# Routing mark rows beside the routed rows, a scatter of gated results in the expert pass, plain loads in the last pass of the mixture

## The chip, the cores and the metric

One Trainium2 chip, one of its cores. The time is the device time of one launch in microseconds, the median of the runs of a kernel. The kernel before took 3118.34 us (three runs, 3116.02 to 3123.04).

## The reference, cut to what matters

An audio tower of two layers over 32 sequences; after the first step each has 384 rows (tokens) of 192 features, 12288 tokens in all. What the change touches is the mixture of experts of layer 0 and the quantisation of layer 1's input, which needs one maximum over all tokens:

```python
def _L0_ffn_ref(x, router_w, w_gate, w_up, w_down, ws_gate, ws_up, ws_down, sg_w, sg_b):
    probs = jax.nn.softmax(x @ router_w, axis=-1)
    gates, idx = jax.lax.top_k(probs, 2)                      # 2 of 8 experts for each token
    gates = gates / jnp.sum(gates, axis=-1, keepdims=True)
    dense_g = jnp.sum(jax.nn.one_hot(idx, 8) * gates[..., None], axis=-2)
    g = jax.nn.silu(jnp.einsum('bsd,edh->bseh', x, w_gate))
    u = jnp.einsum('bsd,edh->bseh', x, w_up)
    expert_out = jnp.einsum('bseh,ehd->bsed', g * u, w_down)
    routed = jnp.einsum('bse,bsed->bsd', dense_g, expert_out)
    shared = jax.nn.silu(x @ ws_gate) * (x @ ws_up) @ ws_down
    alpha = jax.nn.sigmoid(x @ sg_w + sg_b)
    return alpha * shared + (1.0 - alpha) * routed
# ...
h = h + _L0_ffn_ref(_layernorm(h), ...)
# layer 1: xq = fake_quant_sym8(_layernorm(h)), scale = max(abs(x)) / 127 over the whole tensor
```

## The kernel before, in words

The program is one launch of four stages that follow one another; between two stages all engines meet. Each engine has its own instruction stream, written out by hand with semaphores; nothing reorders it. SP issues the plain and the transposing DMAs, POOL the indirect ones (128 rows each, one row for each partition, by an index column in SBUF).

**Front stage** (a step for each sequence b, 29.7 us, software-pipelined: attention of b+2 and b+3, router of b+1, shared expert of b). The router gives for each token two positions, `pos_i` (DVE, `positions`, L1078), in eight expert regions of `xg_dram` ("routed_x_scratch"). POOL's `scatter` (L585) then sends the token rows there, six indirect DMAs of 128 rows for a sequence (3 row groups by 2 choices, L594). POOL's `keep` (L596) copies the positions and the gates `gw2` (DVE, `gate_weights`, L1094) into buffers that live to the last pass. POOL's order in a step is `split_rows`, `front_rstd(b+3,0)`, `scatter`, `keep`, `front_rstd(b+2,1)`, `front_rstd(b+2,2)`; the last gives the reciprocal deviation (L581, L583) for which DVE's `normalise` (L958) of the next step waits.

**Expert pass**: DVE works out a table of 56 tiles of 512 rows (L1341 to L1374), then the moves from positions to result rows (L1380 to L1385). SP writes a blank tile behind each expert's rows (L1235), then for each tile loads 512 routed rows transposed (`load_rows`, L1224) and stores 512 result rows to `yg_dram` ("routed_y_scratch", `store_rows`, L1228). For each tile PE computes gate and up (`gates`, L1268), ACT the silu (L1302, L1304), DVE the product (`hidden`, L1392, L1394), PE the down projection (`down`, L1280), and ACT copies it out of PSUM (`copy_rows`, L1310, one instruction) into one of two `y_tile` buffers. POOL has nothing to do in it beyond three memsets. PE's order is gates of tile j+1, down of tile j, gates of j+2, and so on, and there is one PSUM area for down: down of j+1 waits for the copy of j.

**Last pass of the mixture**: for each sequence c, POOL's `gather` (L1446, L1447, L1453) copies positions and gates and fetches the two result rows of each token by six indirect DMAs; SP loads the base (`base_scratch`: residual and shared expert). DVE's `combine` (L1485, L1490) multiplies by the gates and adds, takes the statistics (L1495, L1502); POOL's `last_norm` (L1458 to L1464) makes the reciprocal deviation; DVE's `largest` (L1508, L1512, L1515) normalises and keeps the largest absolute value; SP stores h3 (L1425). Two parities of all buffers alternate.

**Layer 1** follows with its scale (`allmax`, L1759) and is not touched.

Of the kernel before, what the change touches and what calls it, by code (L numbers as in the profile page):

```python
# [5 lines left out]
ALU = mybir.AluOpType  # L6
# [11 lines left out]
P = 128  # L18
HALF = 64
NT = 3  # L20
# [35 lines left out]
K_TILE = K_CAP + E0  # L56
# [52 lines left out]
def tower(nc, x, w_a, w_b, we_a, we_b, w_down_e, wq_a, wq_b, w_down0, w_out1, w_o, consts, params, out):  # L109
# [8 lines left out]
    xg_dram = nc.dram_tensor("routed_x_scratch", (E0 * CAPR, XW), F16).ap()  # L118
    yg_dram = nc.dram_tensor("routed_y_scratch", (NTILE * TILE, D), F32).ap()
# [4 lines left out]
    with ctx:  # L124
# [85 lines left out]
        gw2 = sb("gw2", [P, NT, 2])  # L210
# [7 lines left out]
        pos_kept = sb("pos_kept", [P, B * NT, 2])  # L218
        row_kept = sb("row_kept", [P, B * NT, 2], U32)
        beyond = sb("beyond", [P, B * NT, 2])  # L220
        moved = sb("moved", [P, B * NT, 2])
        gate_kept = sb("gate_kept", [P, B * NT, 2])
# [58 lines left out]
        nothing = att[:].rearrange("p t n -> p (t n)").bitcast(F16)[:, 0:4 * XW].rearrange("p (k c) -> p k c", c=XW)  # L281
# [8 lines left out]
        final = sb("final", [P, 1])  # L290
        which = sb("which", [P, NTAB])
# [9 lines left out]
        at_i = [sb("at_even", [P, NT, 2], U32), sb("at_odd", [P, NT, 2], U32)]  # L301
        gate_c = [sb("gate_even", [P, NT, 2]), sb("gate_odd", [P, NT, 2])]
# [70 lines left out]
        s_prep = sig("prepared", 16)  # L373

        with nc.Block() as block:
# [8 lines left out]
            def _(dve):  # L384
# [7 lines left out]
                nc.vector.memset(everyone[:], 1.0).then_inc(s_prep.sem, 1)  # L392

            @block.gpsimd
            def _(pool):
                for padded in (xs, xsT_b, qd, kd, hnT_b):
                    nc.gpsimd.memset(padded[:], 0.0).then_inc(s_prep.sem, 1)
                nc.gpsimd.memset(ones[:], 1.0).then_inc(s_prep.sem, 1)
                nc.gpsimd.memset(neghalf[:], -0.5).then_inc(s_prep.sem, 1)
# [58 lines left out]
        kept = sig("kept", 2)  # L458
# [22 lines left out]
        with nc.Block() as block:  # L481
            @block.sync
            def _(sp):
# [70 lines left out]
                step(0, 0)  # L554
                with sp.Fori(1, TAIL, 2) as b:
# [4 lines left out]
                sp.wait_ge(base_stored.sem, base_stored.nth(B - 1))  # L560

            @block.gpsimd
            def _(pool):
# [32 lines left out]
                def keep(b, p):  # L596
                    pool.wait_ge(gate_step.sem, gate_step.nth(b))
                    stand(pool)
                    nc.gpsimd.tensor_copy(pos_kept[:, bass.ds(b * NT, NT), :], pos_i[p][:]).then_inc(kept.sem, 1)
                    nc.gpsimd.tensor_copy(gate_kept[:, bass.ds(b * NT, NT), :], gw2[:]).then_inc(kept.sem, 1)  # L600

                def step(b, p):
# [4 lines left out]
                    if live(b):  # L607
                        scatter(b, p)
                        keep(b, p)
# [1759 lines left out]
```

## Time and profile before

| | us |
|---|---|
| median of the runs | 3118.34 |
| the profiled execution, its own time | 3122.04 |
| its span | 3120.2 |
| front stage | 7.2 to 1064 |
| expert pass: table and blanks, then 56 tiles | 1065 to 1094.7, 1094.7 to 1429.4 |
| last pass of the mixture | 1430 to 1784.8 |
| layer 1 | 1790.7 to the end |

| engine | busy us | share of the span |
|---|---|---|
| PE | 2508.0 | 80% |
| DVE | 2057.6 | 66% |
| ACT | 1341.9 | 43% |
| POOL | 963.9 | 31% |

Windows over the span give each engine's busy time in one stage; the timeline gives single instructions in order with the idle time before each and what ended it; groups of instructions give mean durations.

### The profile page before, as it was taken

To read this page: it belongs to the slowest core of one execution; us is meant where nothing else is said; L and a number is where in the kernel's file an instruction comes from. 1 tells how busy PE (TensorE), PEld (TensorE's weight loads), DVE (VectorE), ACT (ScalarE), POOL (GpSimd) and SP (SyncE) were. 2 spreads that over 40 slices of the span, in tenths; PEclk is the share of its full clock that TensorE was granted. 3 is DMA by queue.
4 is the path that set the end of the run, shared out by engine and by line. 5 is a ranking of instruction groups with operands and counts; after the bars stand their busy time and mean duration, and the time that the engine had idled before them with its cause. 6 is when DMAs were issued, how large, how long until landed. Compare 5 with 4: busy or idle time off the path is not lost. (4 is left out here: it accounts for less than half of the span.)

```text
span 3120.2 us, 60471 instructions
## 1 busy us (share of the span) xinstructions
PE 2508.0 (80%) x17032; PEld 1625.7 (52%) x17033; DVE 2057.6 (66%) x5894; ACT 1341.9 (43%) x2567; POOL 963.9 (31%) x1657
## 2 busy tenths in 40 slices
PE   4799999999999599992000038999999999999998
PEld 3677778777877466771000003444444444444554
DVE  4788788877887422223444447777777777777883
ACT  3434343434433133330000007666666666666664
POOL 0334343434434200004777622222222222222210
PEclk8899999999999899996555559999999999999999
DMA  3222222222222245553333312222222222222210
GB/s 126 80 74 83 70 84 72 80 76 76 81 71 84 93 124 136 136 133 110 106 106 109 91 54 76 73 71 70 70 71 71 70 70 71 72 70 70 70 51 20
DMA packets 339666, 258.90 MB, mean 83 GB/s; under 512 B 150080, under 2 KB 303200, under 8 KB 339360
## 3 DMA queue, kind: packets, MB, share of 16 engines
q1 hardware_dynamic: 321056, 219.44, 24.4%
q0 software_dynamic: 18432, 37.77, 3.8%
q14 instruction: 150, 1.23, 0.1%
q8 instruction: 28, 0.46, 0.1%
HBM read 105.23 MB, written 120.42 MB: 72 GB/s over the span
## 5 line engine op out<-in xcount | busy, mean ns | idle before, releaser
L2029 ACT ACTIVATE big<-ps,cst 128x384 int32<-128x384 f32 x1152 | 604.9, 577 | 275.3 <-PE ps L1841 272.9
L2137 DVE TENSOR_REDUCE negmax<-ps 128x1 f32<-128x384 f32 x1152 | 583.5, 548 | 153.1 <-PE ps L1819 114.4
L337 PE MATMUL ps<-ffx,wa_hi 128*128 128x384 f16 x1152 | 376.7, 328 | 2.3 <-DVE ffx L2189 1.5
L1785 PE MATMUL ps<-id,qnat 128*128 128x128 f16 x192 | 17.2, 229 | 384.8 <-DVE qnat L2121 384.1
L1855 PE MATMUL ps<-big 128*32 128x384 f32 x2304 | 250.6, 507 | 0.4 <-ACT big L2029 0.4
L1785 PEld LDWEIGHTS ps<-id,qnat 128*128 128x128 f16 x192 | 11.4, 101 | 404.6 <-DVE qnat L2121 384.4
L751 PE MATMUL ps<-wdown,gu 128*128 128x192 f32 x1152 | 203.0, 327 | 1.8 <-DVE pos_odd L1092 1.1
L887 ACT ACTIVATE silu<-ps 128x384 f32<-128x384 f32 x192 | 94.3, 491 | 245.7 <-PE ps L337 245.4
L1722 POOL TENSOR_SCALAR nmf<-negmax 128x24 f32<-128x24 f32 x64 | 16.9, 264 | 580.0 <-DVE negmax L2137 580.0
L751 PEld LDWEIGHTS ps<-wdown,gu 128*128 128x128 f32 x1152 | 189.3, 191 | 2.4 <-issue 1.2
L337 PE MATMUL ps<-ffx,wb_lo 128*128 128x384 f16 x576 | 187.8, 326 | 0.0
L337 PE MATMUL ps<-ffx,wb_hi 128*128 128x384 f16 x576 | 187.7, 326 | 0.0
L337 PE MATMUL ps<-ffx,wa_lo 128*128 128x384 f16 x576 | 187.7, 326 | 0.0
L337 PEld LDWEIGHTS ps<-ffx,wa_hi 128*128 128x128 f16 x1152 | 112.1, 97 | 139.2 <-issue 80.8
L1819 PE MATMUL ps<-stacks 48*128 48x384 f16 x576 | 166.4, 342 | 20.5 <-DMA stacks<-parts_scratch 13.8
L1819 PE MATMUL ps<-gu 48*128 48x384 f16 x576 | 165.0, 337 | 17.6 <-DVE negmax L2137 17.5
L1392 DVE TENSOR_TENSOR gu<-ps,stacks 128x512 f32<-128x512 f32 x56 | 38.7, 692 | 207.4 <-PE ps L1268 207.4
L1841 PE MATMUL ps<-stacks 64*128 64x384 f16 x576 | 160.9, 335 | 17.1 <-ACT big L2029 12.1
L1841 PE MATMUL ps<-gu 64*128 64x384 f16 x576 | 157.2, 331 | 14.5 <-ACT big L2029 13.8
L581 POOL TENSOR_SCALAR var<-mv 128x3 f32<-128x3 f32 x96 | 23.0, 239 | 456.9 <-DVE mv L952 456.9
L2083 ACT ACT_TABLE_LOAD x1 | 1.3, 1283 | 364.0 <-PEq L1586 364.0
L1280 PE MATMUL ps<-wdown_e,gu 128*128 x896 | 154.9, 326 | 1.7 <-issue 1.7
(347 smaller groups left out, 6272.6 us busy)
## 6 DMA issues: line engine op xcount, KB each, us to landing
h_scratch<-h SPq DMA_DIRECT2D x48, 288.0 KB, 2.1
routed_y_scratch<-hid SPq DMA_DIRECT2D x28, 384.0 KB, 2.5
routed_y_scratch<-att SPq DMA_DIRECT2D x28, 384.0 KB, 2.6
h2r<-h_scratch SPq DMA_DIRECT2D x32, 288.0 KB, 3.0
base_scratch<-h SPq DMA_DIRECT2D x32, 288.0 KB
big<-base_scratch SPq DMA_DIRECT2D x32, 288.0 KB, 3.2
h_even<-h_scratch SPq DMA_DIRECT2D x32, 288.0 KB, 2.8
parts_scratch<-decay SPq DMA_DIRECT2D x96, 96.0 KB, 1.7
```

Of the source, the lines that this page charges most:

```text
L337: last = nc.tensor.matmul(out_, w, a, start=i == 0, stop=i == len(terms) - 1)
L581: nc.gpsimd.tensor_scalar(vars_[n][:], mvs[n][:, :, 1], 1e-5, None, ALU.add).then_inc(ln_rstd[n].sem, 1)
L751: last = nc.tensor.matmul(D3[:, t, 0:D], gu[:, j, cols(t)], wdown0[:, j, :], start=j == 0, stop=j == HS0 - 1)
L887: nc.scalar.activation(silu[:, i % 2, :], G[i % 2][:, 0:N], ACT.Silu).then_inc(silu_ready.sem, 1)
L1280: last = nc.tensor.matmul(Y4[:, t, 0:D], h_tile[p][j][:, cols(t)], wdown_e[:, bass.ds(e + j, 1), :], start=j == 0, stop=j == 1)
L1392: nc.vector.tensor_tensor(h_tile[p][0], UT[p], s_tile[p][0], ALU.mult).then_inc(hid1_ready.sem, 1)
L1785: last = nc.tensor.transpose(Q16[q][:, c * N + t * P:c * N + (t + 1) * P], qnat[:, t, c * P:(c + 1) * P], id16[:])
L1819: nc.tensor.matmul(S[n % 2], st_[r, h // 2, cols(s % NT)], st_[r, NG + h // 2, :], start=True, stop=True).then_inc(s_psum.sem, 1)
L1841: nc.tensor.matmul(T[n % 2], st_[r, NG + h // 2, cols(s % NT)], st_[r, h // 2, :], start=True, stop=True).then_inc(sT_psum.sem, 1)
L1855: last = nc.tensor.matmul(ct[k * 32:k * 32 + 32], v1[par_][m][:, at:at + 2 * DH], pT[(4 * s + k) % 12].bitcast(F32), start=m == 0, stop=m ...
L2029: nc.scalar.activation(pT[n % 12], T[n % 2], ACT.Relu, scale=LOG2E * BITS, bias=cst[:, K_QSC:K_QSC + 1]).then_inc(p_ready.sem, 1)
L2137: nc.vector.tensor_reduce(negmax[:, s % NT, h % 2, h // 2:h // 2 + 1], S[n % 2], AX.X, ALU.max, negate=True).then_inc(max_ready.sem, 1)
```

## The change

Each routed row gets a companion of two floats, a mark: the row of the result array to which its result belongs (2 × token + choice) and its gate. The marks go by six further indirect DMAs for a sequence into `mark_dram`. In the expert pass SP loads the marks of a tile in place of storing results, ACT multiplies by the gate as it copies out of PSUM (four instructions in place of one), and POOL sends the rows to the tokens' places by four indirect DMAs of 128 rows for each tile. Unused rows carry marks that point behind the tokens' rows. The last pass loads results by one plain DMA for a sequence; its adds lie on POOL and DVE, ACT subtracts the mean, and the maximum is taken per row before the scaling. Eight more blank tiles, and blank marks, are written by SP after the front stage's step 0.

```diff
+                for e in range(E0):                      # SP, front stage, after step(0, 0)
+                    r = slice(E0 * CAPR + e * TILE, E0 * CAPR + (e + 1) * TILE)
+                    sp.dma_start(xg_dram[r, :]..., nothing[:]).then_inc(blanked.sem, 16)
+                    sp.dma_start(mark_dram[r, :]..., nobody[:, E0 + e]).then_inc(blanked.sem, 16)
...
-                def keep(b, p):
+                def mark_rows(b, p):
+                    if live(b - 2):
+                        pool.wait_ge(marked.sem, marked.nth(b - 2))
+                    stand(pool)
+                    nc.gpsimd.tensor_scalar(mark[p][:, :, :, 0], mark[p][:, :, :, 0], float(4 * N), None,
+                                            ALU.add).then_inc(own_ready.sem, 1)
+                    pool.wait_ge(own_ready.sem, own_ready.nth(b))
                     pool.wait_ge(gate_step.sem, gate_step.nth(b))
+                    if live(b - 1):
+                        pool.wait_ge(marked.sem, marked.nth(b - 1))
                     stand(pool)
-                    nc.gpsimd.tensor_copy(pos_kept[:, bass.ds(b * NT, NT), :], pos_i[p][:]).then_inc(kept.sem, 1)
-                    nc.gpsimd.tensor_copy(gate_kept[:, bass.ds(b * NT, NT), :], gw2[:]).then_inc(kept.sem, 1)
+                    for t in range(NT):
+                        for i in range(2):
+                            to = bass.IndirectOffsetOnAxis(ap=pos_i[p][:, t, i:i + 1], axis=0)
+                            nc.gpsimd.indirect_dma_start(mark_dram[:, :], to, mark[p][:, t, i, :], None).then_inc(marked.sem, 16)
...
                         scatter(b, p)
-                        keep(b, p)
                     if live(b + 2):
                         front_rstd(b + 2, 1)
+                    if live(b):
+                        mark_rows(b, p)
+                    if live(b + 2):
                         front_rstd(b + 2, 2)
...
-                def store_rows(k, p):                    # SP, expert pass
-                    sp.wait_ge(y_ready.sem, y_ready.nth(k, p + 1))
-                    sp.dma_start(yg_dram..., y_tile[p]).then_inc(y_stored[p].sem, 16)
+                def load_marks(k, p):
+                    if not isinstance(k, int) or k >= 1:
+                        sp.wait_ge(y_ready.sem, y_ready.nth(k - 1, p + 1))
+                        sp.wait_ge(owner_ready.sem, owner_ready.nth(k - 1, p + 1))
+                    sp.dma_start(mark_tile[p][:], mark_dram[bass.ds(at, TILE), :]...).then_inc(mark_landed[p].sem, 16)
...
+                def send_rows(k, p):                     # POOL, expert pass
+                    pool.wait_ge(mark_landed[p].sem, mark_landed[p].nth(k))
+                    if not isinstance(k, int) or k >= 1:
+                        pool.wait_ge(y_sent[p].sem, y_sent[p].nth(k - 1))
+                    nc.gpsimd.tensor_copy(owner[p][:], mark_tile[p][:, :, 0]).then_inc(owner_ready.sem, 1)
+                    pool.wait_ge(owner_ready.sem, owner_ready.nth(k, p + 1))
+                    pool.wait_ge(y_ready.sem, y_ready.nth(k, p + 1))
+                    for c in range(4):
+                        to = bass.IndirectOffsetOnAxis(ap=owner[p][:, c:c + 1], axis=0)
+                        nc.gpsimd.indirect_dma_start(yt_dram[:, :], to, y_tile[p][:, c, :], None).then_inc(y_sent[p].sem, 16)
...
                 def copy_rows(k, p):                     # ACT
                     act.wait_ge(y_psum.sem, y_psum.nth(k, p + 1))
+                    act.wait_ge(mark_landed[p].sem, mark_landed[p].nth(k))
                     if not isinstance(k, int) or k >= 1:
-                        act.wait_ge(y_stored[p].sem, y_stored[p].nth(k - 1))
-                    nc.scalar.activation(y_tile[p], Y4[:, :, 0:D], ACT.Copy).then_inc(y_ready.sem, 1)
+                        act.wait_ge(y_sent[p].sem, y_sent[p].nth(k - 1))
+                    for c in range(4):
+                        last = nc.scalar.activation(y_tile[p][:, c, :], Y4[:, c, 0:D], ACT.Copy, scale=mark_tile[p][:, c, 1:2])
+                    last.then_inc(y_ready.sem, 1)
...
-                    nc.vector.tensor_tensor(h_tile[p][0], UT[p], s_tile[p][0], ALU.mult).then_inc(hid1_ready.sem, 1)
+                    nc.vector.tensor_tensor(fourth(h_tile[p][0]), by_token(UT[p]), by_token(s_tile[p][0]), ALU.mult).then_inc(hid1_ready.sem, 1)
...
+                def load_parts(c, k, p):                 # SP, last pass
+                    if later(k):
                         sp.wait_ge(h3_ready.sem, h3_ready.nth(c - 2))
                     sp.dma_start(base_in[p], base_dram[c]).then_inc(base_landed[p].sem, 16)
+                    sp.dma_start(y_two[p], y_rows[c]).then_inc(y_landed[p].sem, 16)
...
-                def gather(c, k, p):                     # POOL: two copies, six indirect DMAs
+                def add_base(c, k, p):
+                    pool.wait_ge(base_landed[p].sem, base_landed[p].nth(k))
+                    pool.wait_ge(y_landed[p].sem, y_landed[p].nth(k))
+                    nc.gpsimd.tensor_tensor(part_sum[p], base_in[p], y_two[p][:, :, 0, :], ALU.add).then_inc(part_ready.sem, 1)
...
+                def centre(c, k, p):                     # ACT: h3 minus its mean, per row
+                    act.wait_ge(ln3_stat.sem, ln3_stat.nth(c))
...
                 def combine(c, k, p):                    # DVE
+                    nc.vector.tensor_tensor(h3_out[p][:], part_sum[p], y_two[p][:, :, 1, :], ALU.add).then_inc(h3_ready.sem, 1)
...
+                def row_maxima(c, p):                    # DVE: one reduction of 128x576 to 128x3, two 128x3 steps
```

The table in DVE loses two instructions and gains two, and DVE's moves of the kept positions (L1380 to L1385) go. DVE's preparation before the front stage gains 20 small instructions, POOL's one memset.

## Rows read from the trace of the kernel before

**Rows 1.** Windows: length; busy PE, PEld, DVE, ACT, POOL; clock; DMA share; GB/s.

```profile
600.00:1050.00 450.00, 433.59 (x3116) 352.37 (x3114) 348.57 (x1241) 177.50 (x343) 186.57 (x271) 1.00 0.26 80
1077.00:1089.00 12.00, 0.00 (x0) 0.00 (x0) 3.89 (x12) 0.00 (x0) 0.00 (x0) 0.50 0.78 263
1105.00:1405.00 300.00, 299.99 (x1594) 210.27 (x1593) 70.67 (x102) 102.70 (x154) 0.00 (x0) 1.00 0.52 135
1441.00:1785.00 344.00, 0.00 (x0) 0.00 (x0) 166.70 (x543) 0.00 (x0) 250.62 (x373) 0.50 0.36 106
```

**Rows 2.** Timeline of one sequence of the last pass: start, us, engine, line.

```profile
1602.24 0.33 POOL L1446 COPY at_even<-row_kept 128x6 uint32 x1
...
1603.74 1.20 POOL L1453 DMA_INDIRECT big<-routed_y_scratch,at_even  x1 [0.84 <-POOL gate_even L1447]
...
1610.25 0.95 POOL L1453 DMA_INDIRECT big<-routed_y_scratch,at_even  x1 [0.30 <-issue]
1611.23 0.27 POOL L1458 TENSOR_SCALAR var<-mv_odd 128x3 f32<-128x3 f32 x1
...
1613.04 1.08 DVE L1485 SCALAR_TENSOR_TENSOR h<-big,gate_even 128x192 f32<-128x192 f32 x3 [5.50 <-DMA big<-routed_y_scratch,at_even]
1613.14 0.37 POOL L1446 COPY at_odd<-row_kept 128x6 uint32 x1
```

**Rows 3.** Groups by line, from 1100 to 1780 us: busy us, mean ns, idle before.

```profile
L1392 DVE TENSOR_TENSOR gu<-ps,stacks 128x512 f32<-128x512 f32 x55 | 38.0, 692 | 189.4 <-PE ps L1268 189.4
...
L1310 ACT ACTIVATE att<-ps 128x768 f32<-128x768 f32 x28 | 22.7, 812 | 60.2 <-PE ps L1280 60.2
...
L1512 DVE TENSOR_REDUCE absmax<-xn 128x1 f32<-128x576 f32 x30 | 22.6, 753 | 1.0
```

**Rows 4.** One line of the front stage, POOL: minimum, median, maximum in ns.

```profile
L573 POOL TENSOR_TENSOR xh_even<-xn,xh_even x16: 911/914/917, 82.6 to 999.6; 128x384 f16<-128x384 f32 x16
```

**Rows 5.** Timeline of the expert pass: stores of tiles 2 and 4.

```profile
1118.91 0.39 SPq L1228 DMA_DIRECT2D routed_y_scratch<-hid  x1
1130.58 0.39 SPq L1228 DMA_DIRECT2D routed_y_scratch<-hid  x1
```

**Rows 6.** Timeline of POOL in one step of the front stage.

```profile
599.72 0.88 POOL L583 TENSOR_TENSOR rstd<-var,neghalf 128x3 f32<-128x3 f32 x1
609.45 1.12 POOL L594 DMA_INDIRECT routed_x_scratch<-xh_even,pos_even  x1 [0.18 <-issue]
...
619.33 0.90 POOL L583 TENSOR_TENSOR rstd<-var,neghalf 128x3 f32<-128x3 f32 x1
629.11 0.23 POOL L581 TENSOR_SCALAR var<-mv 128x3 f32<-128x3 f32 x1 [8.88 <-DVE mv L952]
```

**Rows 7.** The same step, DVE: the consumer of that reciprocal deviation.

```profile
602.15 0.93 DVE L958 TENSOR_SCALAR xn<-h,mv,rstd 128x192 f32<-128x192 f32 x3
```

**Rows 8.** Timeline of SP: step 1 of the front stage, and the blanks.

```profile
141.32 0.37 SPq L501 DMA_DIRECT2D h2r<-h_scratch  x1
...
1076.85 9.75 SPq L1235 DMA_DIRECT2D routed_x_scratch<-att  x8
1089.65 1.47 SPq L1224 DMA_TRANSPOSE silu<-routed_x_scratch  x1
```

**Rows 9.** Timeline at the ends of the expert pass and of the last pass.

```profile
1106.91 0.40 SPq L1228 DMA_DIRECT2D routed_y_scratch<-hid  x1
1426.91 0.37 SPq L1228 DMA_DIRECT2D routed_y_scratch<-att  x1
1784.68 0.16 DVE L1515 TENSOR_TENSOR absmax<-absmax 128x1 f32<-128x1 f32 x1
```

**Rows 10.** Issues by line: tile, count, KB each, median us to landing.

```profile
big<-routed_y_scratch,at_even POOLq DMA_INDIRECT x96, 2.6
big<-base_scratch SPq DMA_DIRECT2D x32, 288.0 KB, 3.2
wdown_e<-w_down_e SPq DMA_DIRECT2D x1, 1536.0 KB, 12.8
```

More of the change, by code:

```diff
@@ L217, in tower @@
         filled = sb("filled", [P, E0])
[L218 to L222, printed above, removed]
+        mark = [sb("mark_even", [P, NT, 2, 2]), sb("mark_odd", [P, NT, 2, 2])]
+        nothing = sb("nothing", [P, 4, XW], F16)
+        nobody = sb("nobody", [P, 2 * E0, 4, 2])
         silu = sb("silu", [P, 2, N])
@@ L289, in tower @@
         shift = sb("shift", [P, E0])
-        final = sb("final", [P, 1])
-        which = sb("which", [P, NTAB])
+        mark_tile = [sb("mark_tile_even", [P, 4, 2]), sb("mark_tile_odd", [P, 4, 2])]
+        owner = [sb("owner_even", [P, 4], U32), sb("owner_odd", [P, 4], U32)]
         expert = sb("expert", [P, NTAB])
@@ L300, in tower @@
         h3_out = [h3, ho]
-        at_i = [sb("at_even", [P, NT, 2], U32), sb("at_odd", [P, NT, 2], U32)]
-        gate_c = [sb("gate_even", [P, NT, 2]), sb("gate_odd", [P, NT, 2])]
+        part_sum = [big[:, 3456 + p * 576:3456 + (p + 1) * 576].rearrange("p (t n) -> p t n", t=NT) for p in range(2)]
+        centred = [big[:, 4608 + p * 576:4608 + (p + 1) * 576].rearrange("p (t n) -> p t n", t=NT) for p in range(2)]
+        minus = [sb("minus_even", [P, NT]), sb("minus_odd", [P, NT])]
+        largest = sb("largest", [P, 2, NT])
         st3 = [sb("st3_even", [P, NT, 6]), sb("st3_odd", [P, NT, 6])]
@@ L392, in _ @@
                 nc.vector.memset(everyone[:], 1.0).then_inc(s_prep.sem, 1)
+                nc.vector.memset(largest[:], 0.0).then_inc(s_prep.sem, 1)
+                for p in range(2):
+                    nc.vector.tensor_scalar(mark[p][:, :, :, 0], cst[:, K_OWN:K_OWN + 2 * NT].rearrange("p (t i) -> p t i", i=2),
+                                            float(2 * N * (p - 2)), None, ALU.add).then_inc(s_prep.sem, 1)
+                for e in range(2 * E0):
+                    last = nc.vector.tensor_scalar(nobody[:, e, :, 0], cst[:, K_NONE:K_NONE + 4], float(2 * B * N + e * TILE),
+                                                   None, ALU.add)
+                last.then_inc(s_prep.sem, 1)
+                nc.vector.memset(nobody[:, :, :, 1], 0.0).then_inc(s_prep.sem, 1)
             @block.gpsimd
@@ L398, in _ @@
                 nc.gpsimd.memset(ones[:], 1.0).then_inc(s_prep.sem, 1)
+                nc.gpsimd.memset(nothing[:], 0.0).then_inc(s_prep.sem, 1)
                 nc.gpsimd.memset(neghalf[:], -0.5).then_inc(s_prep.sem, 1)
@@ L457, in tower @@
         gate_step = sig("gate_step", 5)
-        kept = sig("kept", 2)
+        own_ready = sig("own_ready")
+        marked = sig("marked", 2 * NT * 16)
+        blanked = sig("blanked", 4 * E0 * 16)
         g_psum = sig("g_psum", HS0)
@@ L1413, in tower, with later @@
         stat_kept = sig("stat_kept", 2)
+        def later(k):
+            return not isinstance(k, int) or k >= 1
         with nc.Block() as block:
@@ L1497, in combine @@
                     dve.wait_ge(ln3_stat.sem, ln3_stat.nth(c, 1))
-                    if not isinstance(k, int) or k >= 1:
+                    if later(k):
                         dve.wait_ge(stat_kept.sem, stat_kept.nth(c - 2))
@@ L1519, in _ @@
                 combine(1, 0, 1)
-                largest(0, 0)
+                row_maxima(0, 0)
                 with dve.Fori(1, B // 2) as k:
```

196 lines of the change are left out of this document (98 added, 98 removed).

## The prediction

> **What bounds the kernel now.** I read the windows by stage first, because one share over the whole span hides four different limits [rows 1]. In the front stage PE is busy 433.6 of 450 us: PE bounds it, DVE has a fifth left, POOL more than half. In the expert pass PE is busy all the time at full clock and POOL does nothing. In the last pass PE and ACT are at rest, DVE is busy half the time, DMA at 0.36; POOL leads with 250.6 of 344 us, and the timeline shows that it is the bound in truth [rows 2]: each sequence costs 613.14 − 602.24 = 10.9 us of POOL's order without a hole (two copies, six indirect DMAs from 1603.74 to 1611.20 = 7.46 us, the norm), and DVE waits 5.5 us for the sixth of them. 32 times 10.9 is 349 of the pass's 355 us (1430.0 to 1784.8) [rows 9]. Layer 1 is not touched.
>
> So the change takes indirect DMAs off a stage that is bound by them (6 × 32 = 192) and puts 4 × 56 = 224 into the expert pass, which has an idle POOL but a full PE, and 192 more into the front stage, where POOL must find room.
>
> **Last pass.** What remains for POOL: the add of 128x576. Its price comes from POOL's subtraction of 384 columns, 0.914 us [rows 4], so by columns at most 1.37 us for 576; I take 1.3. The norm takes 1613.14 − 1611.23 = 1.9 us [rows 2]. Sum 3.3 us with gaps. DVE is busy 5.3 us a sequence today (166.7 us in 344/10.9 sequences) [rows 1]; the two gated sums (1.08 us each [rows 2]) and the normalising (about 1.0) go, one add as wide as the reduction (0.75 [rows 3]) and a tiny step come, with gaps 3.4 us. ACT about 1.6 us. DMA becomes the largest: 288 KB base, 576 KB results, 288 KB stored are 1.18 MB; at 263 GB/s, the highest rate in the trace [rows 1], 4.5 us. The loop of one parity (two issues 0.9, fixed latency 1.9 which is the 3.2 us of a 288 KB load [rows 10] less its 1.1 us of transfer, 864 KB in 3.4, adds 1.3 and 0.8, gaps 0.3) takes 8.6 us for two sequences, under 9.0 of transfers. I take 4.8 us a sequence, a little over the transfers, since the two loops cannot mesh perfectly. Bounds: 4.0 (transfers hidden, the engines' own order decides) and 6.5, when the rate is what the big weight load shows with others beside it (1536 KB in 12.8 us is 123 GB/s; with the two 576 KB weights in flight, some 210) [rows 10], say 180 GB/s. First result after 7.4 us, then 31 × 4.8, a tail of 3.5: 160 us for 355. **−195 us** (bounds −220 and −142).
>
> The Trainium skill ("DMA: Bandwidth & Descriptors", Measured) gives 341 GB/s for a 1 MB transfer. By that the transfers of a sequence would be an estimated 3.5 us and the pass would run at the lower bound of 4.0, some 25 us less in the sum. This case's trace shows 263 at most, so the trace decides.
>
> **Expert pass, tiles.** PE's pace is (1130.58 − 1118.91)/2 = 5.84 us a tile [rows 5]. POOL's new order for a tile: a copy to integers, 0.2 us, the gap after a copy whose result is the index, 0.84, then four indirect DMAs: 1.20 + 3 × (0.30 + 0.95) = 4.95 [rows 2], 0.1 to the next: 6.1 us. The front stage's scatter, 1.12 us for its first [rows 6], costs nearly the same. That is more than 5.84, so **POOL becomes the bound by 0.26 us a tile**. Is there a longer loop? A y buffer is free when its rows have landed, 2.6 us after the last issue [rows 10]; the copy then takes four ACT instructions, about 1.5 us in place of 0.8 [rows 3]; the other buffer is being sent meanwhile for 6.1 us, so 2 us are spare. The mark load (4 KB) lies some 12 us ahead of its use. SP has one more value to read for each tile but 2 to 3 us free. DVE's product writes in columns 512 bytes apart; it is 0.7 us [rows 3] twice in 5.84 with 2.8 us spare before PE needs it, so up to three times slower costs nothing. Count: the first y is ready at 1106.9 + 0.7, then 56 × 6.1 − 1.1, landing 2.6: 1450.7, where the last store landed at 1426.9 + 2.5 = 1429.4 [rows 9]. **+21 us**. Bounds: +7 if the gap of 0.84 is really 0.18 as before the front stage's scatter [rows 6], when PE stays the bound and only the tail (four issues behind the last copy) remains; +78 if each tile takes 7.1.
>
> **Expert pass, start.** Blanks: eight issues 1.34 us apart, the loads start at 1089.65 [rows 8]. Eight mark blanks go between, of some 0.45 us each (an issue lasts 0.37, the gap after it is small) [rows 8]: **+4 us** (0 to +10). The table keeps its length, and the moves of kept positions ran after it, beside the blanks: nothing.
>
> **Front stage, marks.** POOL's hole lies between 620.23, the end of the second norm, and 629.11, the statistics of the third [rows 6]: 8.88 us. The marks need an add 0.27, a gap 0.2 to 0.84, six DMAs 7.46: done at 628.2 to 628.9. They fit, with 0.2 to 0.9 us left, and behind them the consumer on DVE runs at 602.15 where the deviation was ready at 600.60, 1.5 us later [rows 6, 7]. The two copies that go were not in the way. **0 us**; lower bound 0, since PE leads, upper +15 (half a microsecond in 30 steps). The duration of an indirect DMA with rows of 8 bytes stands in no row; with the pause between, 1.25 us holds for 768-byte rows, 128 in number each time [rows 2], so I take the number of rows as what costs.
>
> The Trainium skill ("DMA: Bandwidth & Descriptors", Specifications) says that below 512 B a transfer is a read-modify-write. That speaks against marks of 8 bytes; it concerns the landing, for which POOL waits a whole step of 29.7 us later. No row here shows such a write from POOL; it is taken up in the slower rival.
>
> **Once each.** Step 1 of the front stage: 16 more issues at 0.45 us are 7 us of SP, with 3.1 MB that take 12 us at 263 GB/s. The load of h2, issued at 141.32 [rows 8], falls behind them all, landing some 10 us later, and DVE's `shared_base` stands first in line for it: +4 (0 to +12). Start: 20 small DVE instructions, about +2.
>
> **Sum** against the profiled execution, 3122.04 = span 3120.2 + 1.8: −195 + 21 + 4 + 0 + 4 + 2 = −164, so 2958; that execution lies 3.7 above the median of the runs, so I say 2956.
>
> **Rivals.**
> - *PE keeps the expert pass.* The gap of 0.84 appears only where POOL has just written the index itself; if it is due to something else, 14 us less: 2942. For it: 0.18 at the scatters. Against: there the index comes from DVE. Chance 0.18.
> - *The last pass is slower in its transfers* (6.5 us a sequence, loops that collide, 180 GB/s): +53: 3009. For it: the loop of a parity is nearly as long as the transfers, and POOL's order (norm of c−1 behind the add of c) ties both. Chance 0.2.
> - *Sends are slower than counted.* If scattered rows land 5 us and more after issue beside the transposes (DMA 0.52 busy), or the loop over marks, owner and copy closes, a tile takes 7.1 us: +57: 3013 to 3035. Chance 0.12.
> - *Slower than before*: marks of 8 bytes hold POOL. An indirect DMA that takes 2.6 us in place of 1.26 makes six of them 15.6 us in a hole of 8.9; the third norm comes 6.9 us late, 1.5 of it is hidden, and 5.4 us in each of 30 steps are +162. It decides from 2.6 us for one; at 3.0 it gives about 3190. Against: neither direction nor content changed the duration so far. By the read-modify-write rule the chance would be larger, were it about issue. Chance 0.04.
> - *It does not do what it says*: POOL stays the bound of the last pass by its adds and norm near 10 us. Its remaining work is 3.3 us by rows. Chance 0.01.
>
> The forecast itself has 0.45. Range: the low end is 2956 with the last pass at 4.0 us and PE at 5.84: −25 − 14 = 2917. The high end takes in both slow rivals, one at a time, with the step-1 stall at its bound: 3040. That leaves out the slow tail, about 0.1 with misjudged sizes. A measurement of this kernel can tell about 0.2%, 6 us; all cases but the slower rival lie far on the faster side: faster 0.95, same 0.01, slower 0.04.
>
> **What would show it.** Windows of the last pass: DVE and POOL each busy over 60%, DMA share near 0.8, a sequence in about 4.8 us. In the expert pass: sends of a tile start 6.1 us apart, POOL without holes, PE just under full, clock still 1.00. In the front stage: marks end before the third norm's statistics, step still 29.7 us. SP's blanks about 1.8 us a pair. The forecast is wrong if POOL's gap differs, if mark DMAs last over 1.5 us, or if the last pass shows DVE waiting for loads over 2 us a sequence.

## The result and the profile after

The changed kernel takes 2884.9 us (2881.7 to 2885.6) where the kernel before took 3117.2 in the same session: a ratio of 0.925, with a 95% interval of 0.924 to 0.927. The forecast was 2956 with a range of 2917 to 3040. The direction was right, the gain 68 us larger than the sum gave, 32 us below the low end.

The windows of the changed kernel, beside [rows 1]. Columns: length; busy PE, PEld, DVE, ACT, POOL; clock; DMA share; GB/s.

```profile
600.00:1050.00 450.00, 440.31 (x3155) 357.13 (x3154) 347.04 (x1236) 178.69 (x343) 279.24 (x350) 1.00 0.31 79
1105.00:1405.00 300.00, 300.00 (x1596) 211.10 (x1595) 109.11 (x104) 124.64 (x307) 207.56 (x256) 1.00 0.54 135
1450.00:1585.00 135.00, 0.00 (x0) 0.00 (x0) 109.64 (x319) 43.19 (x128) 99.04 (x159) 0.50 0.86 267
```

The third line is the last pass. DVE's share went from 0.48 to 0.81, DMA's from 0.36 to 0.86, and the rate is now 267 GB/s. In the second line POOL has taken over 0.69 of the expert pass while PE is still busy all the time. The first line holds a surprise: PE is busier in a front stage that got nothing from the change but more work for POOL.

To find where 237.4 us of span went (3120.2 to 2882.8), I cut both traces at the same four events. The bounds of each stage are read from timelines; the last column is what the prediction said.

| stage, from and to | before | after | difference | predicted |
|---|---|---|---|---|
| front stage (start to the meeting before the table) | 1065.1 | 1056.3 | −8.8 | +6 |
| table and expert pass (to the last pass's first load) | 364.9 | 386.7 | +21.8 | +25 |
| last pass (to layer 1's start) | 360.9 | 143.0 | −217.9 | −195 |
| layer 1, which the diff doesn't touch | 1329.3 | 1296.7 | −32.6 | 0 |

So two stages gave 47 us that no step of the sum had in it, one of them without a changed line. That is the larger part of the miss and was tested first.

In the last pass, a timeline of POOL in the changed kernel, two sequences (against [rows 2]):

```profile
1500.88 1.40 POOL L1501 TENSOR_TENSOR big<-big 128x576 f32<-128x576 f32 x1 [0.68 <-DMA big<-routed_y_scratch]
1502.25 0.24 POOL L1506 TENSOR_SCALAR var<-mv_even 128x3 f32<-128x3 f32 x1
1502.57 1.46 POOL L1508 TENSOR_TENSOR inv_even<-var,neghalf 128x3 f32<-128x3 f32 x1
1504.30 0.19 POOL L1511 COPY stat<-mv_even 128x6 f32 x1 [0.26 <-POOL inv_even L1508]
1504.42 0.19 POOL L1512 COPY rstd<-inv_even 128x3 f32 x1
1506.67 1.40 POOL L1501 TENSOR_TENSOR big<-big 128x576 f32<-128x576 f32 x1 [2.06 <-DMA big<-routed_y_scratch]
```

The six indirect DMAs are gone, and what POOL waits for is the plain load. The pace shows in the stores of h in SP's timeline, the even sequences, 28 sequences apart:

```profile
1458.78 0.35 SPq L1482 DMA_DIRECT2D h_scratch<-h  x1
...
1576.67 0.35 SPq L1482 DMA_DIRECT2D h_scratch<-h  x1
```

117.9 / 28 = 4.2 us a sequence, where it was 10.9.

In the expert pass, POOL and ACT for one tile (timelines, changed kernel):

```profile
1304.84 0.98 POOL L1298 DMA_INDIRECT routed_y_scratch<-hid,owner_even  x1 [0.84 <-POOL owner_even L1292]
1306.13 0.96 POOL L1298 DMA_INDIRECT routed_y_scratch<-hid,owner_even  x1 [0.31 <-issue]
1307.39 0.96 POOL L1298 DMA_INDIRECT routed_y_scratch<-hid,owner_even  x1 [0.30 <-issue]
1308.66 0.96 POOL L1298 DMA_INDIRECT routed_y_scratch<-hid,owner_even  x1 [0.31 <-issue]
1309.62 0.20 POOL L1292 CAST owner_odd<-mark_tile_odd 128x4 uint32<-128x4 f32 x1
1310.67 0.98 POOL L1298 DMA_INDIRECT routed_y_scratch<-att,owner_odd  x1 [0.84 <-POOL owner_odd L1292]
```
```profile
1300.81 1.36 ACT L1363 ACTIVATE hid<-ps,mark_tile_even 128x192 f32<-128x192 f32 x4 [2.15 <-PE ps L1331]
...
1306.67 1.36 ACT L1363 ACTIVATE att<-ps,mark_tile_odd 128x192 f32<-128x192 f32 x4 [2.17 <-PE ps L1331]
```

POOL has no hole, and a tile takes 1310.67 − 1304.84 = 5.83 us there and 1306.67 − 1300.81 = 5.86 at ACT: the 5.84 of [rows 5].

### The profile page after: what moved, and what is told of

Same layout as the page of the kernel before. It is cut to its first block and busy times, and to the rows that moved or that the text cites. A ratio compares the mean times of both kernels' runs of the same rounds, so it can differ in the third digit from the quotient of the medians.

```text
span 2882.8 us, 61511 instructions
## 1 busy us (share of the span) xinstructions
PE 2490.1 (86%) x17032; PEld 1620.7 (56%) x17033; DVE 2036.1 (71%) x5676; ACT 1406.9 (49%) x2863; POOL 1222.2 (42%) x1873
## 5 line engine op out<-in xcount | busy, mean ns | idle before, releaser
L1441 DVE TENSOR_TENSOR gu<-ps,stacks 128x512 f32<-128x512 f32 x56 | 58.8, 1051 | 199.3 <-PE ps L1319 199.3
L1331 PEld LDWEIGHTS ps<-wdown_e,gu 128*128 128x128 f32 x896 | 148.6, 190 | 10.6 <-issue 2.7
L1298 POOL DMA_INDIRECT routed_y_scratch<-hid,owner_even x112 | 108.4, 968 | 62.9 <-issue 27.5
L1144 DVE TENSOR_TENSOR gu<-ps,silu 128x384 f32<-128x384 f32 x192 | 106.3, 553 | 40.3 <-ACT silu L918 26.7
```

Of the source, the lines that this page charges most:

```text
L1144: nc.vector.tensor_tensor(gu[:, i, :], U[i % 2][:, 0:N], silu[:, i % 2, :], ALU.mult).then_inc(hid_ready.sem, 1)
L1298: nc.gpsimd.indirect_dma_start(yt_dram[:, :], to, y_tile[p][:, c, :], None).then_inc(y_sent[p].sem, 16)
L1331: last = nc.tensor.matmul(Y4[:, t, 0:D], h_tile[p][j][:, cols(t)], wdown_e[:, bass.ds(e + j, 1), :], start=j == 0, stop=j == 1)
```

## Experiment 1: the stages that nobody changed

Layer 1's step is the time between two of SP's stores of the output. Three stores in a row show it; first the kernel before, then the changed kernel:

```profile
2076.32 0.41 SPq L1610 DMA_DIRECT2D out<-ho  x1
2118.38 0.42 SPq L1610 DMA_DIRECT2D out<-ho  x1
2155.85 0.41 SPq L1610 DMA_DIRECT2D out<-ho  x1
```
```profile
1869.51 0.41 SPq L1670 DMA_DIRECT2D out<-ho  x1
1907.06 0.41 SPq L1670 DMA_DIRECT2D out<-ho  x1
1944.51 0.41 SPq L1670 DMA_DIRECT2D out<-ho  x1
```

Before, steps of 37.5 and of 39 to 42.1 us take turns; after, each is 37.5. The front stage is alike: 29.6 and 31.4 us before, 29.6 and 29.8 after. Each of these loops takes two steps a turn, so the long step comes once a turn. In it DVE stands still for a time with nothing that it waits for (its timeline, kernel before: two turns of the front stage, and one of layer 1):

```profile
204.16 0.56 DVE L1000 TENSOR_SCALAR qk_min<-ps 128x384 f32<-128x384 f32 x1 [2.91 <-issue]
...
265.69 0.56 DVE L1000 TENSOR_SCALAR qk_min<-ps 128x384 f32<-128x384 f32 x1 [3.49 <-issue]
...
2092.97 1.54 DVE L2137 TENSOR_REDUCE negmax<-ps 128x1 f32<-128x384 f32 x3 [2.37 <-issue]
```

And the queue that brings instructions moved more in the kernel before (its page, then the page of the changed kernel: packets, MB, share):

```profile
q14 instruction: 150, 1.23, 0.1%
```
```profile
q14 instruction: 33, 0.27, 0.0%
```

That is 117 packets of 8.2 KB more. Each of the two loops makes 13 turns, so it goes back to its start 12 times; in the steady part of both loops the trace of the kernel before has five such packets a turn, and the changed kernel has hardly any there. The trace's records of the branch at a loop's end show the stall itself: in the kernel before, DVE's next record begins 2.9 to 3.6 us after each of the 24 branches taken, in the changed kernel 0.3 to 0.4 us after it. My theory was that DVE's loops are fetched anew in each turn, depending on where they begin in DVE's stream of instructions, and that the change moved them by accident: in the built programs the front loop begins at DVE's instruction 302 before and 322 after, the loop of layer 1 at 1325 and 1305. It can be tested on the kernel before by adding instructions of no use ahead of the loop:

```diff
+        spare = sb("spare", [P, 128])
...
+                for n in range(20):
+                    nc.vector.memset(spare[:, n:n + 1], 0.0)
                 dve.wait_ge(s_const.sem, s_const.nth(0))
```

> The kernel before with 20 tiny memsets put on DVE ahead of its preparation, nothing else (the changed kernel has 20 more instructions there). Theory placement: every second step of the front stage and of layer 1 is long in the kernel before (31.4 for 29.6 us, 39 to 42 for 37.5) because DVE's loop body lies where it has to be read in again at each turn; 20 instructions further on the front loop lies as in the changed kernel. Then the front stage's steps are all 29.6 to 29.8 us and the front stage ends some 20 us earlier; instruction packets in the front stage fall from 71 to about 10. Layer 1 is moved by 20 too, and may stay slow: about 3098, or 3065 if it is cured as well. Theory content: the steps became shorter in the changed kernel because DVE no longer waits for POOL's copies of positions and gates (the kept waits). Then padding changes nothing: 3117 to 3119.

Measured: 3069.1 us against 3119.7, a ratio of 0.984 (0.982 to 0.986). **Twenty more instructions make the kernel before 50 us faster.** Its front steps are 29.6 and 29.8 us, layer 1's 37.5 each, and the queue moves 30 packets. The second kernel adds 88 more at the start of the last pass, ahead of layer 1's loop alone.

> As before it, and 88 further tiny memsets on DVE at the start of the last pass, where it waits 10 us for its first gather. Theory placement, with blocks of the size of one instruction packet (8 KB, 128 instructions by an estimate): layer 1's loop is moved by 108, which is where the changed kernel has it (20 earlier) up to a whole block. Both loops are cured: 3117 - 21 - 33 = 3063, all steps of layer 1 37.5 us. Theory content: 3117 to 3121.

Measured: 3067.8, ratio 0.984 (0.982 to 0.986), 31 packets: the first twenty had cured both loops. The third has 128 in place of the 20.

> The kernel before with 128 tiny memsets ahead of DVE's preparation. Theory placement with a period of one block of 128 instructions: everything lies as in the kernel before, so nothing is cured and the time is 3117 to 3121 (the memsets lie beside the load of the constants, up to 3 us). If only any shift helps, or a longer period holds, 3060 to 3098.

Measured: 3119.4, ratio 1.000 (0.999 to 1.001), and 151 packets. All of the gain is gone again, so what counts is the place and not how many there are, and the place comes round after **128 instructions** (a shorter period that divides 128, such as 64, would fit these runs as well). The fourth puts 108 in front of the changed kernel, which brings its front loop to 430, as far into such a period as 302.

> The changed kernel with 108 tiny memsets ahead of DVE's preparation, which puts its front loop back where the kernel before has it, up to a block of 128. Theory placement: the long steps come back in the front stage (31.4 us every second step), about 21 us, layer 1 unknown (0 or 33): 2906 or 2939. Theory content: 2885 to 2888.

Measured: 2947.1 (2939.7 to 2954.1), ratio 0.944 (0.943 to 0.946): 62 us slower than the changed kernel, where the expectation had 21 or 54. Its front loop stands still again, on the same line of the source (timeline of DVE, one turn apart):

```profile
600.58 0.56 DVE L1034 TENSOR_SCALAR qk_min<-ps 128x384 f32<-128x384 f32 x1 [4.14 <-issue]
...
663.09 0.56 DVE L1034 TENSOR_SCALAR qk_min<-ps 128x384 f32<-128x384 f32 x1 [4.47 <-issue]
```

and its page has

```profile
q14 instruction: 94, 0.77, 0.2%
```

By the records of the branches, the front loop takes 4.2 to 6.3 us for each of its 12 returns, and the loop of layer 1 takes 0.3 to 0.4, as in the changed kernel.

All starts that were run, as the remainder by 128:

| loop | slow at | clean at |
|---|---|---|
| front | 46 (before, the 128, the changed kernel with 108) | 66 (before with 20, changed kernel) |
| layer 1 | 45 (before, the 128) | 65, 25 (before with 20, with 20 + 88), 25 (changed kernel), 5 (changed kernel with 108) |

The Trainium skill ("Runtime: NRT & Kernel Launch", Instruction fetch mechanics) says that fetching ahead is sequential and that a taken branch whose target lies outside a window of two pages stalls until the target has been fetched. The trace agrees with the kind of stall: 2.4 to 4.5 us once a turn, and packets with it. It doesn't agree in size: the Trainium skill's blocks are 16 KiB or 256 instructions, while here the packets of this queue have 8.2 KB (those of a second one, q8, have 16.4) and the pattern comes back after 128. Not explained by these runs: why the front loop stands still for longer in the changed kernel with 108 (its front stage is 62 us longer in the profiled run, where in the kernel before the twenty instructions took off 20), why layer 1, whose branches are clean there, takes 7 us more all the same, and where between the remainders 25 and 65 the slow stretch begins and ends.

What it means for the comparison: with both kernels clean, the change is worth 3069.1 − 2884.9 = 184 us; the sum had 164. The other 48 us belong to where the loops of the kernel before happen to lie. With the changed kernel in the bad place it is 2947, inside the range.

## Experiment 2: what binds the last pass

The kernels from here on load the routed rows, and the front stage's rows, by plain DMAs in place of transposing ones; their numbers are not the reference's. The base of comparison is that alone:

```diff
-                    sp.dma_start_transpose(x_tile[p], xg_dram[bass.ds(at, TILE), :])
+                    sp.dma_start(x_tile[p]..., xg_dram[bass.ds(at, TILE), :].rearrange("(p k) c -> p k c", k=4))
```

> The base of the experiments that follow: the changed kernel whose two transposing loads (rows of a tile in the expert pass, rows of a sequence in the front stage) are plain loads of the same bytes, 4 and 3 rows to a partition. The matmuls then get rows that are not transposed, so the output is not the reference's; routing and all counts of instructions stay. Expected: PE still bounds the expert pass at 5.84 us a tile and the front stage at 29.7 us, the last pass and layer 1 as before them: 2878 to 2888, each stage within 5 us of the changed kernel. If the transposes cost something that the profile does not show, it is shorter.

Measured: 2883.6 (2880.0 to 2886.6), ratio 0.925 (0.924 to 0.927): the same as the changed kernel, so what follows is compared with it. The last pass had two candidates for its bound: transfers (share 0.86) and DVE (0.81). One kernel takes from the first, one from the second.

```diff
-                    sp.dma_start(y_two[p], y_rows[c])
+                    sp.dma_start(y_two[p][:, :, 0, :], y_rows[c][:, :, 0, :])
```

> The plain-load base whose last pass loads only the first choice's result row of each token and adds it twice (the second choice's results are left out of the output). The transfers of a sequence fall from 1.18 to 0.88 MB. Theory transfers: DMA at 0.86 busy and 267 GB/s sets the 4.25 us of a sequence; then it falls to 3.4 to 3.6 us, where DVE (3.4 us busy) takes over, and the time falls by 20 to 27 us under the base. Theory engines: DVE or the order of POOL and DVE sets it; then the time stays within 5 us of the base.

(The sum then adds the first choice's row twice.) Measured in two runs: 2864.0, ratio 0.919 (0.917 to 0.921), 20 us under the base. From its first load to layer 1's start the pass takes 123.1 us, where the base takes 143.9, and a sequence 3.6 us. The second leaves the load whole and takes DVE's row maximum over 8 of 192 columns:

```diff
-                    nc.vector.tensor_reduce(largest[:, 1, :], centred[p], AX.X, ALU.max,
+                    nc.vector.tensor_reduce(largest[:, 1, :], centred[p][:, :, 0:8], AX.X, ALU.max,
```

> The changed kernel with plain row loads (output not the reference's), and in the last pass the row maximum is taken over 8 of the 192 columns: DVE's reduction there falls from 0.75 to about 0.15 us, some 0.6 us a sequence. Theory 'the transfers bind the last pass': the pass keeps its 4.25 us a sequence and the time is 2879 to 2884. Rival 'DVE's order binds it' (it is busy 81% of the pass): 32 x 0.6 = 19 us less, 2865.

Measured: 2880.2 (2878.7 to 2882.0), ratio 0.923 (0.922 to 0.925), 3 us under the base. Windows of the pass, first the short maximum and then the base:

```profile
1450.00:1575.00 125.00, 0.00 (x0) 0.00 (x0) 83.06 (x292) 39.16 (x116) 92.68 (x146) 0.50 0.88 271
```
```profile
1450.00:1575.00 125.00, 0.00 (x0) 0.00 (x0) 103.02 (x292) 39.17 (x116) 90.55 (x147) 0.50 0.87 272
```

DVE has 20 us less to do, and the same 292 instructions in the same time at the same rate. **DVE does not bind the pass, the loads do**; an engine that is busy at 0.81 is not its bound. One thing is left open. SP issues the loads of a sequence as soon as the sum two sequences earlier is done (DVE's sum ends at 1509.05, the load is issued at 1509.21), so the loop of one parity, load, add, sum and load again, has no slack either, and half a load shortens that loop as well as the transfers. Whether the rate of the transfers or this loop through two buffers sets the 4.2 us was not tested; a third buffer would tell. The pass came out faster than predicted because 1.18 MB in 4.21 us is 280 GB/s over the steady part, above the 263 that was the best the trace of before had shown, and the loops of the two parities mesh without the 0.3 us that I had added.

## Experiment 3: who paces the expert pass

The prediction gave the tiles to POOL at 6.1 us. In the changed kernel POOL has no hole, yet the pace is PE's. The kernel below takes the copy to integers off POOL, and with it, so I thought, the gap of 0.84 behind it:

```diff
-                    nc.gpsimd.tensor_copy(owner[p][:], mark_tile[p][:, :, 0]).then_inc(owner_ready.sem, 1)
...
+                    nc.scalar.activation(owner[p][:], mark_tile[p][:, :, 0], ACT.Copy).then_inc(owner_ready.sem, 1)
                     for c in range(4):
```

> The plain-load base with the cast of the owners' column moved from POOL to ACT (one more small ACT instruction a tile, ahead of the four gated copies); output as the base's. It takes the 0.2 us cast and the 0.84 us gap behind it off POOL's 5.82 us a tile. Theory PE: PE's 5.84 us a tile is the bound of the expert pass, POOL only fits in. Then tiles stay 5.84 us, POOL gets holes of 0.5 to 0.8 us a tile, and the time is that of the base within 4 us. Theory POOL: POOL paces it, and tiles shorten. Theory gap: the 0.84 us stands only where POOL wrote the index itself; here it should be about 0.2.

Measured: 2880.5 (2879.2 to 2883.8), ratio 0.924 (0.923 to 0.926). Its timelines, ACT's gated copies of one tile and POOL's first send of that tile and of the next one of the same parity:

```profile
1300.69 1.34 ACT L1363 ACTIVATE att<-ps,mark_tile_odd 128x192 f32<-128x192 f32 x4
1302.83 0.97 POOL L1297 DMA_INDIRECT routed_y_scratch<-att,owner_odd  x1 [1.06 <-ACT att L1363]
...
1314.50 0.97 POOL L1297 DMA_INDIRECT routed_y_scratch<-att,owner_odd  x1 [1.06 <-ACT att L1363]
```

POOL's send before had ended at 1301.77, ACT's copies of y ended at 1302.03: POOL now does wait for y, and a tile still takes (1314.50 − 1302.83) / 2 = 5.84 us. PE is the pace. The third theory of the expectation fails: from the end of ACT's copies to the send it is 0.80 us again, although here ACT wrote the index and the data. So the gap does not depend on who wrote the index. The records of POOL's waits suggest what it does depend on: in the front stage of the changed kernel the wait ahead of a scatter is over at 604.66 and the scatter starts at 605.57, 0.91 us later, but POOL's norm runs until 605.39 in between, so only 0.18 us of it show. That is a reading of the records, not a test. In the changed kernel POOL's order has the same length: 0.20 + 0.84 + 0.98 + 3 × 1.26 = 5.80. The two are level, and POOL's copy costs only the tail: the last send starts 1.3 us earlier without it (1422.9 against 1424.2). The few us of the total are near what this comparison can tell.

## Experiment 4: the marks in the front stage

The prediction had them fit into POOL's hole with 0.2 to 0.9 us left. The changed kernel, POOL's timeline (against [rows 6]):

```profile
616.41 0.26 POOL L618 TENSOR_SCALAR mark_even<-mark_even 128x6 f32<-128x6 f32 x1
617.52 1.09 POOL L628 DMA_INDIRECT routed_mark_scratch<-mark_even,pos_even  x1 [0.85 <-POOL mark_even L618]
...
623.97 0.96 POOL L628 DMA_INDIRECT routed_mark_scratch<-mark_even,pos_even  x1 [0.30 <-issue]
625.23 0.24 POOL L599 TENSOR_SCALAR var<-mv 128x3 f32<-128x3 f32 x1 [0.29 <-DVE mv L983]
```

A DMA of 128 rows of 8 bytes takes POOL 0.96 us, as one with rows of 768 bytes does. They fit with 0.3 us to spare. Whether the hole was really full was tested by sending each mark twice, the first time to a spare array:

```diff
+                    for target in (spare_dram, mark_dram):
                         for t in range(NT):
                             for i in range(2):
```

> The changed kernel with plain row loads (output not the reference's), and each step of the front stage sends its six marks twice, first to a spare array: POOL gets six more indirect DMAs, 7.6 us, into a hole that was 8.9 us before the change and has about 0.3 us left in it. Theory 'the hole was full': the third norm comes 7.4 us later in each of 30 steps, of which 1.5 is hidden: 5.5 to 6 us a step, 3030 to 3080. Rival 'POOL has slack beyond that hole' (it is busy under half of the stage, so a late norm is made up elsewhere in the step): under 2945.

Measured: 3127.4 us (3123.5 to 3131.3), ratio 1.002 (1.001 to 1.003): all of the change's gain is gone. The trace has steps of 37.5 us where the base has 29.7. The theory of the full hole holds, and its size was too low: 7.6 us of added work (6 x 1.27) cost 7.8 a step. Nothing of it was hidden, where I had counted on 1.5 us of cover between the deviation and its consumer. Its timeline shows the third norm right behind the last of the twelve:

```profile
627.21 0.96 POOL L630 DMA_INDIRECT routed_mark_scratch<-mark_odd,pos_odd  x1 [0.30 <-DVE mv L985]
...
633.54 0.96 POOL L630 DMA_INDIRECT routed_mark_scratch<-mark_odd,pos_odd  x1 [0.31 <-issue]
634.52 0.27 POOL L600 TENSOR_SCALAR var<-mv 128x3 f32<-128x3 f32 x1
```

DVE's statistics came in at about 627 (the first line names them as what came last), and the norm starts at 634.52 with no pause. So the "0 us" of the prediction was right by 0.3 us: the step of the change with the least room lay here, and each further microsecond of POOL in it costs 32 on the total (243.7 us against the base, for 7.6).

## Experiment 5: ten microseconds between the passes

In the changed kernel the last send starts at 1431.07 and has landed at 1433.41. The last pass starts ten later (timelines of POOL and SP):

```profile
1431.07 0.96 POOL L1298 DMA_INDIRECT routed_y_scratch<-att,owner_odd  x1 [0.30 <-issue]
...
1443.06 0.34 SPq L1477 DMA_DIRECT2D big<-base_scratch  x1
```

The record of POOL's own drain, by which each engine ends a stage before it meets the others, fills it: 9.2 us from 1433.63 to 1442.83. In the kernel before, the drain of 7.2 us stood at the end of the last pass, where POOL had sent indirect DMAs, from 1782.82 to 1790.05; there it is 0.37 us after the change. First test: no meeting, SP waits for the last sends itself and the last pass follows in the same stage.

```diff
+                for p in range(2):
+                    sp.wait_ge(y_sent[p].sem, y_sent[p].nth(NPAIR - 1))
                 load_parts(0, 0, 0)
```

> The plain-load base with no meeting of all engines between expert pass and last pass: SP waits for the two semaphores of the sent rows and then loads; output as the base's. In the changed kernel POOL drains for 9.2 us at that meeting (1433.6 to 1442.8) although its last rows have landed at 1433.4. Theory drain: the drain is what the meeting costs, and without it the last pass starts right after the landing: 9 to 10 us under the base. Theory landing: POOL's indirect DMAs are not complete for 9 us, and the plain loads behind them are held up in the same way: within 3 us of the base.

Measured: 2879.8 (2878.2 to 2880.8), ratio 0.924 (0.922 to 0.925). The first load starts at 1428.2, 8.0 us before the base's, but the drain has moved to the end of the last pass, 9.5 us long from 1569.48, though the last indirect DMA had landed 140 us before. So it isn't a wait for transfers under way. Second test: the same with one drain on POOL directly behind its last send.

```diff
+                nc.gpsimd.drain()
                 add_base(0, 0, 0)
                 add_base(1, 0, 1)
```

> As the merged kernel (expert pass and last pass in one block, rows loaded without transposing, so the output is not the reference's), with one explicit drain of POOL directly behind its last send. Theory 'a debt of POOL': the 9.5 us that POOL's drain took at the next meeting are owed once, whenever POOL is first asked to drain after its indirect DMAs. Paid here it runs from about 1426 to 1436, beside the sends' landing and the first loads of the last pass, which land at about 1435; the drain at the end of the last pass falls to some 0.4 us, and the time is about 8 us below the merged kernel's 2880: 2870 to 2875. Rival 'a price of the meeting': the drain costs 9 us at the end of a block in which indirect DMAs were sent, whatever was drained before; then it stays at the end and the time is 2880, or up to 2888 if the explicit one delays the first add.

Measured: 2878.0 (2875.4 to 2882.7), ratio 0.923 (0.921 to 0.924). The explicit drain takes 9.2 us from 1427.87, and the one at the end 0.37. It is **a debt that POOL pays once**, at its first drain after indirect DMAs, and not a price of the meeting. But I expected 8 us of gain and measured 2, hardly more than the comparison tells. POOL's first add shows why; first the merged kernel, then that with the drain:

```profile
1433.06 1.40 POOL L1502 TENSOR_TENSOR big<-big 128x576 f32<-128x576 f32 x1 [6.31 <-DMA big<-routed_y_scratch]
```
```profile
1437.23 2.75 POOL L1502 TENSOR_TENSOR big<-big 128x576 f32<-128x576 f32 x2 [10.96 <-issue]
```

The rows were there at 1433, not at 1435, and the drain ends at 1437.07. SP's third load, which needs the first result, comes at 1440.75 in place of 1435.42: in a pass that its loads bind, 5.3 of the 9.2 us are given back at once, and some 1.4 more by its end. The last kernel has both, this and ACT's copy of the owners:

> The kernel with the explicit drain, and the copy of the owners to integers moved from POOL to ACT. It adds what two edits gave alone: about -3 for the cast (2880.5 against 2883.6) and what the drain gives. If the gains add, 2868 to 2873, under every kernel of this case; if the drain is a price of the meeting, 2877 to 2885.

Measured: 2876.4 (2873.4 to 2878.5), ratio 0.922 (0.920 to 0.923), 7 us under the base of plain loads and the lowest of the kernels that leave no work out, but above the 2868 to 2873 of gains that add up. What sets the drain's length is open: it does not grow with the number of indirect DMAs before it, for at the end of the front stage it lasts 3.0 us behind 576 of them (experiment 4), 5.0 behind 384 (changed kernel) and 6.7 behind 192 (before), at the end of the expert pass 9.2 behind 224. The one at the end of the front stage is partly exposed too: in the changed kernel all other engines are ready at 1053.5 and POOL's drain ends at 1056.1.

## Why the prediction was wrong

Term by term, in spans: −237.4 measured, −164 predicted.

- **"Layer 1 is not touched" was the step that failed**, and the front stage with it. I took a stage whose lines don't change to keep its time. Its steps took turns between 37.5 and 39 to 42 us in the trace of before, with idle time "by issue" on DVE, and I hadn't looked at them. Experiment 1 shows the cause and its size, 50 us. Layer 1 gave 32.6 of it and the front stage 20: it ends at 1065.0 in the kernel before and at 1045.0 with the twenty instructions. In the changed kernel it ends at 1056.2, since 1.4 us of later start, some 7 in the first steps and 2.5 of POOL's drain came on top.
- **Last pass**: the mechanism held (DVE and POOL both over 0.6, and experiment 2 shows that the loads bind and DVE does not), the size did not: 4.2 us a sequence, not 4.8, which makes 31 × 0.6 = 19 us; a longer start and tail took 2 back. 5 more came from the drain, which no longer ends this pass. The 341 GB/s that the Trainium skill gives for a 1 MB transfer ("DMA: Bandwidth & Descriptors", Measured) wasn't reached, but my ceiling of 263 was too low also. It was the rate of one stretch of 12 us with rows of 768 bytes, and the last pass moves rows of 1536 and 2304; whether the rows are the reason was not tested. One slip in the working changed nothing: 3.2 − 1.1 is a latency of 2.1 us, not 1.9, which makes the loop of one parity 8.8 us and not 8.6; it takes 8.4.
- **Tiles**: the gap of 0.84 appeared, as forecast; the first send did not take the 1.20 us of [rows 2] but 0.98, and no 0.1 us lies between tiles. So POOL needs 5.8 instead of 6.1, and PE keeps the pace. From the start of the row loads to the landing of the last send the pass became 8.4 us longer, the "+7" of the lower bound. The rival that had 0.18 was right in its outcome, PE keeps the pass, and not in its way there: the gap did not go. That the gap appears only where POOL has written the index itself, which both the forecast and this rival rested on, is refuted by experiment 3.
- **The drain**: +9 us, in no step and no rival. It cancels 9 of the 13 us by which the tiles came out under the sum.
- **Blanks**: +4.3 us from the table's start to the first row load (28.9 against 24.6); predicted +4. Right, though a pair takes about 2.1 us and not 1.8:

```profile
1067.10 0.35 SPq L1268 DMA_DIRECT2D routed_x_scratch<-nothing  x1
1067.64 0.34 SPq L1269 DMA_DIRECT2D routed_mark_scratch<-nobody  x1
1069.17 0.34 SPq L1268 DMA_DIRECT2D routed_x_scratch<-nothing  x1
```

- **Marks**: right, with 0.3 us left; experiment 4 shows how little it was. Rows of 8 bytes showed nothing in POOL's 0.96 us; they land 3.2 us after the issue, where the gathers of before took 2.6 [rows 10], and only POOL's last wait of the stage, until 1050.9 and ahead of its drain, stands behind that.
- **Step 1**: h2's load starts at 154.76, where before it was issued at 141.32 [rows 8]. Between SP's stores of h, the first three steps take 36.1, 35.6 and 35.9 us, where before they took 34.8, 35.3 and 30.3: +7 for the +4 forecast, inside the bounds.
- **DVE's strided product**: 1.05 us for 0.69 [rows 3], hidden as forecast:

```profile
L1441 DVE TENSOR_TENSOR gu<-ps,stacks 128x512 f32<-128x512 f32 x56 | 58.8, 1051 | 199.3 <-PE ps L1319 199.3
```

The range failed because every bound was built on the stages that the change touches. With both kernels clean of the stall the gain is 184 us, where the sum gave 164 and its bounds reached 203. The changed kernel with its front loop in the bad place lies 173 under the kernel before (3119.7 − 2947.1). Either would have been inside the range.

## What to carry to other kernels

Before pricing a change, read the step times of every loop, those of untouched stages too: a step that comes out longer every other time, with an engine idle by "issue" and packets on the instruction queue to match, is time that any edit ahead of the loop can give or take, and a few instructions of no use in front tell how much. Relieve each candidate for a stage's bound by itself; an engine busy at 0.8 beside transfers at 0.86 gave nothing clear of the noise when it was relieved, and half a load gave 20 us. Where a stage sends indirect DMAs from POOL, count a drain behind it, and ask whether something that needn't POOL can run meanwhile.

## What the runs showed of the hardware

- The place of two DVE loops in its instruction stream is worth 50 us in the kernel before (1.6%), and that of the front loop 62 us in the changed one. A slow loop spends 2.9 to 3.6 us at each return to its start (4.2 to 6.3 in the changed kernel with 108), a clean one 0.3 to 0.4. 20 instructions ahead cure both loops, 128 do nothing.
- POOL's first drain after indirect DMAs takes 3.0 to 9.5 us, at the same place much the same: 9.2 us right behind the last landing, 9.5 us 140 us behind it, and 0.37 us if one has been made since.
- An indirect DMA of 128 rows costs POOL 0.96 us and a pause of 0.30 for rows of 8 bytes as for rows of 768; the first after a copy that makes its index or data stands about 0.8 us behind it: 0.84 behind POOL's own copy, 0.80 behind ACT's.
- Loads of 288 and 576 KB and stores of 288 KB, all plain, together ran at 267 GB/s over a window of the last pass and at 280 by the pace of its steady part; the highest rate read in the kernel before was 263.
